# The last 128 rows of a sparse graph attention as two tiles of 64 rows

## The diff under test

The last 128 rows (group 7, tile 8) become tiles 8 and 9 of 64 rows each. A row lies on two lanes, p and p + 64, and each lane holds half of the columns; so a half tile has two chunks in place of four, four segments in place of eight, and keeps eight columns in a lane in place of sixteen. The edges of 64 rows are dealt to two blocks of 128 (`RUNS`), one for each quarter of 32 rows, with a prefix over the two lanes' quarters and a mask of pairs in place of quarters. Both half tiles add into the PSUM bank of group 7. There is one more round of the loop; the order behind the loop changes, too: the mixing of group 6 stands with the similarities of tile 8, and the normalisations of groups 3 to 6 move. The norms of the own rows are dealt to the two lanes by four small matmuls in round 5.

```diff
-TILES = GROUPS + 1
+TILES = GROUPS + 2
+HALVES = (TILES - 2, TILES - 1)
+HALF = P // 2
...
+RUNS = [0] + [QUADS] * (TILES - 3) + [2, 2]
+PLACED = [SEGW] + [WORDS] * (TILES - 3) + [WORDS // 2] * 2
...
-KEEP = [32, 16, 32, 16, 16, 16, 16, 16, 16]
+KEEP = [32, 16, 32, 16, 16, 16, 16, 16, 8, 8]
...
-CAP = [HUB_CAP] + [QUADS * n for n in QUAD_BLOCKS[1:]]
+CAP = [HUB_CAP] + [RUNS[t] * QUAD_BLOCKS[t] for t in range(1, TILES)]
...
-CANDS = [SEGW] + [PARTS * 8 * r for r in ROUNDS[1:]]
+CANDS = [SEGW] + [PLACED[t] // SEGW * 8 * ROUNDS[t] for t in range(1, TILES)]
...
+CHUNKS = [1] + [CPT] * (GROUPS - 1) + [CPT // 2] * 2
+FIRST = [sum(CHUNKS[:t]) for t in range(TILES + 1)]
+NCH = FIRST[TILES]
...
-                r = 8 * ROUNDS[t]
-                for s in range(PARTS):
+                r, parts = 8 * ROUNDS[t], PLACED[t] // SEGW
+                for s in range(parts):
                     at = dve.max(cand[:, s * r:s * r + 8], ps[:, s * SEGW:(s + 1) * SEGW])
...
             spread(TILES - 3)
+            normalise(GROUPS - 5)
             products(TILES - 2, 0)
-            more_squares(TILES - 2)
-            mix(GROUPS - 3)
+            mix(GROUPS - 2)
             similarities(TILES - 2)
...
             spread(TILES - 2)
-            normalise(GROUPS - 5)
             normalise(GROUPS - 4)
             last_squares()
             products(TILES - 1, 0)
...
-            with_own(GROUPS - 2)
             similarities(TILES - 1)
             spread(TILES - 1)
-            mean(GROUPS - 2)
             normalise(GROUPS - 3)
+            normalise(GROUPS - 2)
             with_own(GROUPS - 1)
             mean(GROUPS - 1)
...
-            normalise(GROUPS - 2)
             normalise(GROUPS - 1)
...
-                here = CPT * (t + 1)
+                here = FIRST[min(t + 2, TILES)] - 1
                 if t > 1:
                     convert_to(here)
-                    save_gT(*pairs[0])
-                if t > 1:
-                    save_gT(*pairs[1])
+                    for pair in pairs[0:2]:
+                        save_gT(*pair)
...
+                if t == TWICE_AT:
+
+                    pe.wait_ge(own_n, norms_to(GROUPS))
+                    for i in range(2):
+                        for p in range(2):
+                            pe.matmul(sel_ps[p * HALF:(p + 1) * HALF, 509 + i:510 + i], cf_sb[:, C_ID + i * HALF:C_ID + (i + 1) * HALF],
+                                      lanes[:, GROUPS, 2:3], start=True, stop=True, skip_group_check=True)
...
+                elif t in HALVES:
+
+                    for h in range(KD):
+                        for p, j, n in part:
+                            for q in range(QUADS):
+                                b = q % 2
+                                row = rows[:, h, (GROUPS - 1) * P + (t - HALVES[0]) * HALF + b * Q:(GROUPS - 1) * P + (t - HALVES[0]) * HALF + (b + 1) * Q]
+                                at = pe.matmul(st_of[t][q * Q:(q + 1) * Q, 0:P], row, gT[:, p % 2, b * D + h * P:b * D + (h + 1) * P], start=(h == 0), stop=(h == KD - 1), skip_group_check=True)
```

More of the change, by code:

```diff
@@ L46 @@
 HUB_CAP = 5
-ROUNDS = [0, 1, 2, 1, 1, 1, 1, 1, 1]
-ONES = [6, 3, 3, 3, 3, 3, 3, 3, 3]
-KEEP = [32, 16, 32, 16, 16, 16, 16, 16, 16]
-QUAD_BLOCKS = [None, 1, 2, 1, 1, 1, 1, 1, 1]
-CAP = [HUB_CAP] + [QUADS * n for n in QUAD_BLOCKS[1:]]
+ROUNDS = [0, 1, 2, 1, 1, 1, 1, 1, 1, 1]
+ONES = [6, 3, 3, 3, 3, 3, 3, 3, 3, 3]
+KEEP = [32, 16, 32, 16, 16, 16, 16, 16, 8, 8]
+QUAD_BLOCKS = [None, 1, 2, 1, 1, 1, 1, 1, 1, 1]
+CAP = [HUB_CAP] + [RUNS[t] * QUAD_BLOCKS[t] for t in range(1, TILES)]
 PLACES = [P * HUB_CAP] + [P * n for n in QUAD_BLOCKS[1:]]
@@ L65 @@
 EXTRA = 3
+TWICE_AT = 5
 EPS_LN = 1e-5
@@ L69 @@
 NONE = N
-CANDS = [SEGW] + [PARTS * 8 * r for r in ROUNDS[1:]]
+CANDS = [SEGW] + [PLACED[t] // SEGW * 8 * ROUNDS[t] for t in range(1, TILES)]
 CW = max(b * c for b, c in zip(ONES, CANDS))
 DOTS = 256
+COLUMNS = GROUPS + 3
 C_ID = 0
@@ L77 @@
 C_TRIQ = C_TRI + P
-C_IOTA = C_TRIQ + P
+C_TRIP = C_TRIQ + P
+C_IOTA = C_TRIP + P
 C_SEG1 = C_IOTA + P
@@ L81 @@
 C_SEGH = C_SEG2 + PARTS * 16
-C_ROW = C_SEGH + SEGW
-C_OWN = C_ROW + TILES
-C_EDGE = C_OWN + TILES
+C_SEGP = C_SEGH + SEGW
+C_ROW = C_SEGP + PARTS // 2 * 8
+C_OWN = C_ROW + COLUMNS
+C_EDGE = C_OWN + COLUMNS
 C_PACK = C_EDGE + NB
 C_QUAD = C_PACK + G
-C_ONE = C_QUAD + QUADS
+C_PAIR = C_QUAD + QUADS
+C_ONE = C_PAIR + 2
 C_HALF = C_ONE + 1
@@ L103, in group, with column @@
 def group(t):
-    return max(t - 1, 0)
+    return min(max(t - 1, 0), GROUPS - 1)
+def column(t):
+    return t if t < HALVES[0] else t + 1
+CHUNKS = [1] + [CPT] * (GROUPS - 1) + [CPT // 2] * 2
+FIRST = [sum(CHUNKS[:t]) for t in range(TILES + 1)]
+NCH = FIRST[TILES]
 def tile_chunks(t):
-    return [0] if t == 0 else [1 + CPT * (t - 1) + c for c in range(CPT)]
+    return list(range(FIRST[t], FIRST[t + 1]))
 def chunk_place(n):
-    return (0, 0) if n == 0 else ((n - 1) // CPT + 1, (n - 1) % CPT)
-NCH = 1 + CPT * GROUPS
+    t = max(u for u in range(TILES) if FIRST[u] <= n)
+    return t, n - FIRST[t]
 IN_MASK = 2 * BLOCKS * P * 2 // (4 * D)
@@ L169, in build @@
         gathered_mem = sb("gathered_mem", [P, GATHERED], F32)
-        lanes = sb("lanes", [P, TILES, EXTRA + KMAX], F32)
+        lanes = sb("lanes", [P, COLUMNS, EXTRA + KMAX], F32)
         lanesq = sb("lanesq", [P, QUADS * (EXTRA + KEEP[HEAVY])], F32)
@@ L203, in build @@
         deg = sb("deg", [P, TILES], BF16)
-        tri = sb("tri", [P, 2, P], BF16)
+        tri = sb("tri", [P, 3, P], BF16)
         last = sb("last", [P, TILES], F32)
@@ L215, in build @@
         exps = sb("exps", [P, NB], F32)
-        ss_own = sb("ss_own", [P, TILES], F32)
-        sim_own = sb("sim_own", [P, TILES], F32)
-        exp_own = sb("exp_own", [P, TILES], F32)
+        ss_own = sb("ss_own", [P, 1 + GROUPS], F32)
+        sim_own = sb("sim_own", [P, 1 + GROUPS], F32)
+        exp_own = sb("exp_own", [P, 1 + GROUPS], F32)
         mixed = sb("mixed", [P, D + 1], F32)
@@ L251, in build @@
         quad_ones = cf_sb[:, C_QUAD:C_QUAD + QUADS]
+        pair_ones = cf_sb[:, C_PAIR:C_PAIR + 2]
         one = cf_sb[:, C_ONE:C_ONE + 1]
-        own_norms = lanes[:, :, 2:3].rearrange("p t o -> p (t o)")
+        own_norms = lanes[:, 0:1 + GROUPS, 2:3].rearrange("p t o -> p (t o)")
         words_ps = bank("words_ps")
@@ L392, in agg_of, with ones_of @@
             return 1 + max(t for t in range(TILES) if OFF[t] <= j - V_SLOTS)
+        def ones_of(t):
+            return pair_ones if t in HALVES else quad_ones
         def squares_before(pair, parity):
@@ L400, in norms_to @@
         def norms_to(t):
-            return 1 + (t + 1) // 2
+            return 1 + (min(t, GROUPS) + 1) // 2
         def is_general(eng):
@@ L431, in load_chunk @@
                 else:
-                    sp.dma_start(adj_sb[:, n % RING, :], adj[t - 1, c]).then_inc(adj_in[n % RING], 16)
+                    sp.dma_start(adj_sb[:, n % RING, :], adj[group(t), c + (CHUNKS[t] if t == TILES - 1 else 0)]).then_inc(adj_in[n % RING], 16)
             def load_x(a):
@@ L551, in _ @@
                     col_norms(t - 1)
-            normalise(GROUPS - 3)
             normalise(GROUPS - 2)
@@ L626, in neighbours @@
                 c, b, k = CANDS[t], ONES[t], KEEP[t]
-                seg = C_SEGH if t == 0 else C_SEG1 if ROUNDS[t] == 1 else C_SEG2
+                seg = C_SEGH if t == 0 else C_SEGP if t in HALVES else C_SEG1 if ROUNDS[t] == 1 else C_SEG2
                 all_codes = codes[:, 0:b * c]
@@ L647, in neighbours @@
                 between(first + b, points(t))
-                then(dve.scalar_tensor_tensor(all_codes, all_codes, cf_sb[:, C_OWN + t:C_OWN + t + 1], all_codes, ALU.not_equal, ALU.mult))
-                top = op(dve.max(lanes[:, t, EXTRA:EXTRA + 8], all_codes))
+                then(dve.scalar_tensor_tensor(all_codes, all_codes, cf_sb[:, C_OWN + column(t):C_OWN + column(t) + 1], all_codes, ALU.not_equal, ALU.mult))
+                top = op(dve.max(lanes[:, column(t), EXTRA:EXTRA + 8], all_codes))
                 dve.scalar_tensor_tensor(found[:, 0:b * c], all_codes, 0.0, one.broadcast_to([P, b * c]), ALU.is_gt, ALU.mult, accum_out=deg[:, t:t + 1]).then_inc(deg_ready, 1)
@@ L654, in neighbours @@
                     done(top)
-                    less = op(dve.match_replace(all_codes, lanes[:, t, at - 8:at], all_codes, 0.0))
+                    less = op(dve.match_replace(all_codes, lanes[:, column(t), at - 8:at], all_codes, 0.0))
                     between(first + b + r, points(t))
                     done(less)
-                    top = op(dve.max(lanes[:, t, at:at + 8], all_codes))
+                    top = op(dve.max(lanes[:, column(t), at:at + 8], all_codes))
                 done(top)
@@ L663, in select @@
                 wide = PLACES[t]
-                start = lanes[:, t, 0:1]
+                start = lanes[:, column(t), 0:1]
                 dve.wait_ge(prefix_done, t + 1)
+                if t == TWICE_AT:
```

(69 more changed lines are left out.)

## The program it belongs to

```python
Wh = x @ W.T                                  # x 8192x256, W 256x256
norms = norm(Wh, axis=1, keepdims=True)
sim = Wh @ Wh.T / (norms * norms.T + 1e-8)
mask = (adj > 0) | eye(8192)                  # adj 8192x8192 int32, sparse
alpha = softmax(where(mask, sim, -inf), axis=1)
out = layernorm(x + alpha @ Wh)               # over the 256 columns, eps 1e-5
```

## Where the time went without the edit

| | us |
|---|---|
| median of 3 runs | 183.27 |
| range of the runs | 182.4 to 187.8 |
| the profiled execution: its time | 183.26 |
| the profiled execution: span of the slowest core | 181.5 |
| spans of the eight cores | 176.3 to 181.5 |

### Its profile

How to read it: one execution, slowest core, us unless ns; L and a number is a source line. 1 busy time by engine, 2 the same in 40 slices (tenths; PEclk the granted TensorE clock), 3 DMA queues, 4 the chain that set the end, 5 groups by cost and what they waited for, 6 DMA issues and landing times.

```text
span 181.5 us, 3618 instructions; the slowest of 8 cores (176.3 to 181.5 us)
## 1 busy us (share of the span) xinstructions
PE 133.8 (74%) x1168; PEld 96.3 (53%) x1168; DVE 114.4 (63%) x513; ACT 109.2 (60%) x167; POOL 74.3 (41%) x116
## 2 busy tenths in 40 slices
PE   0059994696999699549998995797897697769300
PEld 0048843355587496229776754564764565547100
DVE  6389630752699925094735968478678668744780
ACT  3214983878297795484798699369967632436100
POOL 2000347202600277807400762770781780773530
PEclk9999997569699957955899697559659659999955
DMA  4994999999997899999987899799799220020102
GB/s 153 253 272 144 341 266 323 292 286 293 259 314 228 298 289 275 331 304 293 282 266 245 253 277 287 227 323 319 256 318 354 70 69 29 24 69 2 58 31 70
DMA packets 9374, 41.01 MB, mean 226 GB/s; under 512 B 1623, under 2 KB 3934, under 8 KB 5766
## 3 DMA queue, kind: packets, MB, share of 16 engines
q1 hardware_dynamic: 7382, 36.40, 62.8%
q0 software_dynamic: 1968, 4.33, 9.8%
HBM read 40.73 MB, written 1.05 MB: 230 GB/s over the span
## 4 chain that ended last, share of the span: by engine, by line
DMA 44%; PE 17%; DVE 16%; ACT 7%; issue 7%; another core or an unknown queue 3%; POOL 3%; DVEq 0%; SPq 0%; POOLq 0%; ACTq 0%
DMA adj_sb<-adj 40%; PE v L1212 7%; ACT mask L931 5%; PE words_ps L1130 3%; PE t L1159 3%; DMA adj_sb<-adj_h 2%; DMA gathered_mem<-x,idx 2%; DVE squares_out L730 1%; POOL gathered_mem L502 1%; DVE cand_all L609 1%; PE st_ps L1188 1%; PE v L1274 1%; DVE words_left L614 1%; DVE z L769 1%
## 5 line engine op out<-in xcount | busy, mean ns | idle before, releaser
L931 ACT ACTIVATE mask<-adj_sb,minus_half 128x2048 bf16<-128x2048 int32 (+2 forms) x33 | 63.6, 1941 | 9.4 <-DMA adj_sb<-adj 6.8
L502 POOL DMA_INDIRECT gathered_mem<-x,idx x41 | 42.3, 1033 | 23.7 <-DVE idx L697 11.0
L1212 PE MATMUL v<-wT_sb,gT 128*128 128x256 f32 x156 | 48.8, 466 | 0.3 <-ACT gT L973 0.3
L1212 PEld LDWEIGHTS v<-wT_sb,gT 128*128 128x128 f32 x156 | 34.5, 233 | 7.7 <-issue 1.8
L609 DVE MAX8 cand_all<-words_ps 128x8 f32<-128x64 f32 x64 | 9.2, 217 | 22.1 <-PE words_ps L1130 13.7
L512 POOL TENSOR_TENSOR n_col<-ss,cf_sb 128x4 f32<-128x4 f32 (+2 forms) x9 | 1.8, 197 | 49.4 <-DVEq L731 45.6
L983 ACT ACTIVATE gathered_mem<-v 128x512 f32<-128x512 f32 (+1 forms) x22 | 11.6, 543 | 17.1 <-PE v L1212 10.7
L1130 PE MATMUL words_ps<-packw,mask 128*128 128x8 bf16 x520 | 16.6, 167 | 7.1 <-ACT mask L931 5.9
L1130 PEld LDWEIGHTS words_ps<-packw,mask 128*128 128x128 bf16 x520 | 15.2, 99 | 9.5 <-ACT mask L931 7.8
L1159 PE MATMUL t<-cf_sb,gathered_mem 128*128 128x128 f32 x82 | 16.1, 336 | 3.8 <-DMA gathered_mem<-x,idx 3.8
L973 ACT ACTIVATE gT<-t 128x512 f32<-128x512 f32 (+1 forms) x21 | 11.8, 580 | 10.8 <-PE t L1159 10.5
(11 more groups left out here) (147 smaller groups left out, 222.0 us busy)
## 6 DMA issues: line engine op xcount, KB each, us to landing
adj_sb<-adj SPq DMA_DIRECT2D x28, 1024.0 KB
adj_sb<-adj SPq DMA_DIRECT2D x4, 896.0 KB
x_sb<-xown SPq DMA_DIRECT2D x2, 512.0 KB, 9.7
out<-z SPq DMA_DIRECT2D x8, 128.0 KB, 1.7
gathered_mem<-x,idx POOLq DMA_INDIRECT x41, 8.0
adj_sb<-adj_h SPq DMA_DIRECT2D x1, 512.0 KB
cf_sb<-cf SPq DMA_DIRECT2D x1, 469.0 KB
w_sb<-w SPq DMA_DIRECT2D x1, 256.0 KB, 6.9
```

The source lines that it names most:

```text
L502: pool.indirect_dma_start(out=x_slot(j), out_offset=None, in_=x, in_offset=bass.IndirectOffsetOnAxis(ap=idx[:, j:j + 1].bitcast(U32), axis=0),
L931: act.activation(to, of, ACT.Sign, bias=minus_half[:, :]).then_inc(converted, 1)
L1212: at = pe.matmul(v_ps[p % 2][:, b * D:(b + 1) * D], gT[:, p % 2, b * D + h * P:b * D + (h + 1) * P], wT_sb[:, h, :], start=(h == 0), stop= ...
```

## A guess before measuring

Transfers set the pace up to the last adjacency load, then a tail of dependent work. A 9.7 us added round, less 2.5 to 3.5 us before it and 5 us in the tail, gave 1.8 us later: 185.0 us, range 181.2 to 188.0.

## On the chip

Change in run time: +3.4%.

The changed kernel took 190.22 us (median of 4 runs), against 183.2 us before. In some executions the cores of one die run at a lower clock and the time is some per cent longer; without these it is 189.3 against 183.14 us, 1.034 times as long, with a 95% interval of 1.018 to 1.050. So the kernel got slower; whether by more than 2% the interval does not settle. The median lies above the range of the prediction, 181.2 to 188.0 us.

A forecast was written before the change was run, and what follows sets the result against it.

The forecast's parts named there:

- First step: Ahead of the added round: the first half tile's select comes about 2.5 to 3.5 us earlier, near 149 us.
- The wait for packed words: Before the eight MAX8 on VectorE: a wait of 1.14 us was to disappear.
- the wait for the row products: VectorE's wait of 1.15 us, behind the last chunk's conversion, was probably to disappear for the first half tile.
- Second step: Between the two half tiles' selects: one more round on the chain, 5.3 us plus 4.4 us, 9.7 us.
- Third step: In the tail: fewer gathers 2.5 us, no projection ahead about 1.5 us, group 6's mixing moved about 1 us; 5 us back.
- the strongest way to a slower end: In both rounds: slow projections (3.67 us for eight matmuls) delay the prefix, adding 3 to 4 us; slower by over 2%: 0.23.

## Review

### Why the prediction was wrong: the added round was seen, its returns were overrated

**The main cause of the slower end is the added round.** Up to the select of tile 7, the step on VectorE that begins the listing of the last full tile, both kernels do the same. Behind it the second half tile needs a whole round of its own (select, lists, indices, mixing, similarities, words, neighbours, prefix) after that of the first half, 10.4 us on the median core, and two half tiles return less than that: 1.3 us ahead of it and 3.2 us behind it. With the second half's 64 rows left out, the stretch from tile 7's select to the last normalisation fell from 43.7 to 34.3 us, and the time to 180.72 us. The kernel before worked out all 128 rows in 38.1 us of this stretch, so half of the rows was worth 3.8 us there, and as a tile of its own it cost 9.4 us.

The prediction had this structure, with an added round of 9.7 us, 2.5 to 3.5 us gained before it and 5 us in the tail: 1.8 us later, 185.0 us. All three terms were sized too kindly, and the medians of the stretch give 5.6 us (38.1 to 43.7 us). On the slowest cores 38.3 us became 44.0 us; that core's select of tile 7 came 1.3 us later (139.37 against 138.08 us), and what follows the last normalisation was 0.4 us shorter. Together that is the span's 6.6 us.

**First step: the first half's select comes 2.5 to 3.5 us earlier.** It came 1.3 us earlier, counted from tile 7's select (13.46 to 12.11 us). The wait for packed words did go, and the shorter VectorE work is there. The step that failed is the forecast that, with it, the wait for the row products would probably go, too. On four cores, the slowest among them, that wait became 2.6 to 2.9 us, where it had been 1.15 us on the slowest core before. The products no longer stand behind the last chunk's conversion, but they still stand behind TensorE's lists, packing, transposes and a projection of 3.0 to 3.5 us on all eight cores. TensorE's order is the smaller part of it, though: on these four cores VectorE went on only 1.6 to 2.1 us after the recorded end of the products, against 0.07 us on the slowest core before. Without that delay the slowest core would have gained some 3.5 us (an estimate: 13.9 less 12.4 us, and 2.0 us of delay), as forecast. On the other four cores there was no wait for the products, but one of 1.4 to 3.7 us for the store of an earlier group, for which the prediction had no term. With half of the projections of the two tiles ahead left out the stretch was 10.5 us, 3.0 us below that of the kernel before; so on the median core the forecast gain was there when TensorE had less to do.

**Second step: a round of 9.7 us.** It took 10.4 us (10.1 to 11.7), and 11.3 us in a second profile. The 9.7 us were VectorE's rows alone. VectorE's own work came to less, 8.8 to 9.2 us, and its waits of 1.3 to 2.8 us, for which the prediction had no term in this round, brought it to 10.4 us. In the kernel before, the products of tile 7 on TensorE ran beside the listing and the gathers of tile 8, with no select behind them; now the last select stands behind them and behind the packing of tile 9. On the slowest core the whole wait, 1.27 us, is for TensorE's prefix ahead of the last select. With half of the projections left out the round took 9.8 us, and 9.1 to 9.3 us on the four cores where 0.34 us of waiting for the prefix was all that was left.

**Third step: 5 us back in the tail.** 3.2 us came back (24.6 to 21.4 us), 4.0 us in the second profile. On three of the eight cores it was 5.0 to 5.3 us (19.3 to 19.6 us left), as forecast; there the last projections took 1.0 to 1.1 us for four matmuls. On the other five they took 1.9 to 2.1 us, at the lower of TensorE's two clock levels, 1.2 in place of 2.4 GHz: on the slowest core the granted clock was 1.00 up to 170 us, with TensorE busy for 2.95 of the last 5 us, and 0.56 on average from 170 to 175 us. On the slowest core of the kernel before TensorE was busy for 3.59 us of the 5 us up to 165 us, just ahead of the same projections, and the clock stayed at 1.00. With two half tiles TensorE has less to do around the last gathers, and the clock falls just before the projections at the end. Short matmuls in those gaps kept the clock from falling and brought the tail to 19.8 us. The Trainium skill, page "TensorE: Matmul & The Clock Gate", Part 1, says that activity releases the throttle and idleness brings back the half rate; the trace agrees, with 0.56 and 1.00 for the same work without and with the added matmuls.

**What of the slower end was named.** The prediction named projections at the low speed in both rounds as the strongest way to a slower end, 188.5 us. In kind that was part of it: filling TensorE's gaps returned 2.3 us of the stretch. But 1.6 us of that came back at the very end, where the prediction counted on full speed (0.8 us against the second profile). And before the change, too, the first projection behind tile 7's select had taken up to 3.78 us, so this one was no new loss but a gain that did not come.

**What the transfers had to do with it.** They did not delay the typical core up to tile 7's select, which came at 135.0 us before and at 134.8 and 135.9 us in two profiles of the changed kernel. Behind it they did on four cores, by the store just told of: on one of them it was issued at 127.52 us, right behind the last adjacency load, and landed at 136.45 us. What an earlier store would return was not tried. How far apart single cores lie is left open; the changed kernel's profiles had latest selects of 139.4 and 142.6 us, that of the kernel before 138.1 us. Why VectorE goes on so late after the products is open, too. It is not a matter of this change alone: with the second half left out all four cores of one die show it (0.75 to 3.07 us), and in the kernel before two cores do (1.7 and 1.9 us). It was not tried to list the second half while tile 7's products run, which is what the added round would need.

### What to carry to other kernels

In this kernel each tile passes through an in-order loop, and a half tile cost a whole round there. So price such a split by the round's chain on every engine in the loop, here 10.4 us against 3.8 us that half the rows were worth; whether halves whose chains overlap would do better was not tried. Look, too, at what each engine's next step waits for on all cores: here the wait in the same stretch was for row products on four cores and for an old store on the other four. And do not count on the full clock for matmuls at the end of a kernel unless the trace shows TensorE busy just before them.

### What the hardware showed that was not expected

The clock at the end depended on work of no use: some 0.65 to 1 us of matmuls on constants in each of TensorE's gaps shortened the last projections (1.9 to 2.1 us for four matmuls on five cores became 1.0 to 1.3 us on all eight), and the tail got shorter, not longer. In the changed kernel the gaps before the fall were short, at most 1.3 us each between 161.7 and 172.3 us on the slowest core.

On four cores of one die VectorE's step that waited for TensorE's row products started 1.6 to 2.1 us after their recorded end; in the kernel before it started 0.07 us after it on the slowest core. The cause is open.
